# Three-pass split products for the gates and the residual of a recurrent mixer, with a new order of steps

## What was changed

`kh` and `res` now use the same three-pass form as `up`. For that the weights `kh_w` and `pw` are split once, in the set-up, into a rounded half (`_hi`) and the remainder (`_lo`), and in every layer of every stream `u` is split by a copy on ScalarE (`u_hi`) and a subtraction on VectorE (`u_lo`). The halves share the buffers `x_hi` and `x_lo` with the split of the normalised values. The product `pw` of layer 0 stays plain fp32. All four strings of `ORDER` and the table `LATE` are replaced (the strings are left out below).

```diff
--- before.py
+++ after.py
@@ -298,16 +298,16 @@
 STREAMS = 2 * NCH
 
 ORDER = {
...
-           "300032101221223212332332",
...
+           "330303331330120210102111",
...
 }
-LATE = {"pe": (0, 9, 0, 4), "act": (0, 5, 0, 0), "dve": (0, 3, 0, 1), "pool": (0, 0, 0, 0)}
+LATE = {"pe": (0, 2, 10, 13), "act": (0, 0, 5, 8), "dve": (0, 1, 4, 8), "pool": (0, 0, 2, 2)}
 DVE_RELU = 1
 
 
@@ -338,6 +338,8 @@
             step("act", "pw_out")
             norm(0, 1)
             step("act", "n1")
+        step("act", "u_hi", i)
+        step("dve", "u_lo", i)
         step("pe", "kh", i, j=0)
         step("pe", "kh", i, j=1)
         step("act", "g_cand", i)
@@ -394,7 +396,8 @@
 
 
         pw = sb("pw", [D, LAYERS, D])
-        kh_w = sb("kh_w", [D, LAYERS, 2 * D])
+        pw_hi, pw_lo = sb("pw_hi", [D, LAYERS, D], F32R), sb("pw_lo", [D, LAYERS, D], F32R)
+        kh_hi, kh_lo = sb("kh_hi", [D, LAYERS, 2 * D], F32R), sb("kh_lo", [D, LAYERS, 2 * D], F32R)
         w1_hi, w1_lo = sb("w1_hi", [D, LAYERS, HID], F32R), sb("w1_lo", [D, LAYERS, HID], F32R)
         w2 = sb("w2", [D, LAYERS, HT, D])
         ident = sb("ident", [D, D])
@@ -451,11 +454,12 @@
                     act.wait_ge(loaded, 16 * len(loads))
                     for i in range(LAYERS):
                         op = nc.scalar.activation(w1_hi[:, i, :], w132[:, i, :], ACT.Copy, scale=ln2g[:, i:i + 1])
-                    op.then_inc(hi_done, 1)
-                    nc.scalar.activation(kh_w[:, 0, :], f32[:, 0, :], ACT.Copy)
+                    nc.scalar.activation(pw_hi[:], pw[:], ACT.Copy)
+                    op = nc.scalar.activation(kh_hi[:, 0, :], f32[:, 0, :], ACT.Copy)
                     act.wait_ge(folded, 1)
                     for i in range(1, LAYERS):
-                        nc.scalar.activation(kh_w[:, i, :], kh_ps[i][:, 0:2 * D], ACT.Copy)
+                        op = nc.scalar.activation(kh_hi[:, i, :], kh_ps[i][:, 0:2 * D], ACT.Copy)
+                    op.then_inc(hi_done, 1)
 
                 @block.vector
                 def _(dve):
@@ -464,6 +468,10 @@
                     for i in range(LAYERS):
                         stt(out=w1_lo[:, i, :], in0=w132[:, i, :], scalar=ln2g[:, i:i + 1],
                             in1=w1_hi[:, i, :].bitcast(F32), op0=ALU.mult, op1=ALU.subtract)
+                    tt(pw_lo[:], pw[:], pw_hi[:].bitcast(F32), ALU.subtract)
+                    tt(kh_lo[:, 0, :], f32[:, 0, :], kh_hi[:, 0, :].bitcast(F32), ALU.subtract)
+                    for i in range(1, LAYERS):
+                        tt(kh_lo[:, i, :], kh_ps[i][:, 0:2 * D], kh_hi[:, i, :].bitcast(F32), ALU.subtract)
                     dve.wait_ge(folded, 1)
                     biases = bias_ps[:, 2:2 * LAYERS].rearrange("p (i k) -> p i k", k=2)
                     nc.vector.tensor_copy(take_b[:, 1:], biases[:, :, 0])
@@ -510,8 +518,8 @@
             w.fm = sems(f"s{q}_feature_major")
             w.m0 = sems(f"s{q}_m_normed")
             w.n1 = sems(f"s{q}_u_normed")
-            w.x_hi_done = sems(f"s{q}_normed_hi")
-            w.x_lo_done = sems(f"s{q}_normed_lo")
+            w.x_hi_done = sems(f"s{q}_u_hi_then_normed_hi")
+            w.x_lo_done = sems(f"s{q}_u_lo_then_normed_lo")
             w.dw0 = sems(f"s{q}_dw_first")
             w.dw = sems(f"s{q}_dw_taps")
             w.res = sems(f"s{q}_res")
@@ -605,19 +613,16 @@
                         nc.tensor.matmul(main, pw[:, 0, :], w.u[:], start=True, stop=True).then_inc(w.pw, 1)
                     elif kind == "kh":
 
-                        if i == 0:
-                            pe.wait_ge(w.n1, it + 1)
-                        else:
-                            pe.wait_ge(w.dw, (e + 1) * (TAPS - 1) + 1)
+                        pe.wait_ge(w.x_lo_done, e * 2 + 1)
                         to, cols = (side, slice(0, D)) if j else (main, slice(D, 2 * D))
-                        nc.tensor.matmul(to, kh_w[:, i, cols], w.u[:], start=True, stop=True).then_inc(w.kh, 1)
+                        three(to, kh_hi[:, i, cols], kh_lo[:, i, cols], w.x_hi[:], w.x_lo[:]).then_inc(w.kh, 1)
                     elif kind == "res":
 
                         pe.wait_ge(w.cand_done, e + 1)
-                        nc.tensor.matmul(main, pw[:, i, :], w.u[:], start=True, stop=True).then_inc(w.res, 1)
+                        three(main, pw_hi[:, i, :], pw_lo[:, i, :], w.x_hi[:], w.x_lo[:]).then_inc(w.res, 1)
                     elif kind == "up":
                         if j < 2:
-                            pe.wait_ge(w.x_lo_done, e + 1)
+                            pe.wait_ge(w.x_lo_done, e * 2 + 2)
                         else:
                             relu_done(pe, w, e, j - 2)
                         cols = slice(j * D, (j + 1) * D)
@@ -668,6 +673,12 @@
                             act.wait_ge(w.m_done, it * (LAYERS - 1) + i)
                         op(w.u[:], w.m[:, TAPS - 1:], ACT.Identity, scale=dw[:, i, TAPS - 1:TAPS], bias=dwb[:, i:i + 1]
                            ).then_inc(w.dw0, 1)
+                    elif kind == "u_hi":
+                        if i == 0:
+                            act.wait_ge(w.n1, it + 1)
+                        else:
+                            act.wait_ge(w.dw, (e + 1) * (TAPS - 1) + 1)
+                        op(w.x_hi[:], w.u[:], ACT.Copy).then_inc(w.x_hi_done, 1)
                     elif kind == "g_cand":
                         act.wait_ge(w.kh, e * 2 + 1)
                         op(w.cand[:], main, ACT.Sigmoid, bias=cand_b[:, i:i + 1]).then_inc(w.gates, 1)
@@ -726,6 +737,9 @@
                             dve.wait_ge(w.res, it * (LAYERS - 1) + i)
                             stt(out=w.cand[:], in0=main, scalar=pwb[:, i:i + 1], in1=w.y[:], op0=ALU.add, op1=ALU.add
                                 ).then_inc(w.total, 1)
+                    elif kind == "u_lo":
+                        dve.wait_ge(w.x_hi_done, e * 2 + 1)
+                        tt(w.x_lo[:], w.u[:], w.x_hi[:].bitcast(F32), ALU.subtract).then_inc(w.x_lo_done, 1)
                     elif kind == "cand":
 
                         dve.wait_ge(w.gates, e * 3 + 1)
@@ -736,7 +750,7 @@
                         dve.wait_ge(w.cand_done, e + 1)
                         tt(w.take[:], w.take[:], w.cand[:], ALU.mult).then_inc(w.take_done, 1)
                     elif kind == "n_lo":
-                        dve.wait_ge(w.x_hi_done, e + 1)
+                        dve.wait_ge(w.x_hi_done, e * 2 + 2)
                         tt(w.x_lo[:], main, w.x_hi[:].bitcast(F32), ALU.subtract).then_inc(w.x_lo_done, 1)
                     elif kind == "scan":
```

More of the change, by code:

```diff
@@ L300 @@
 ORDER = {
-    "pe": "0323133130111201013121230103022201332013100002003010212122322223133003333012201121311112103300301210"
-           "0320212012032223321003310131302233211121103300301021000321022122223203303313303110221321111023100300"
-           "300032101221223212332332",
[L304 to L308, removed]
+    "pe": "0231311302302120222232120132300333310233131020020031000031302010121031211311023000000020322121221232"
+           "2103303303313301121211111203230000030121302212012322322331333331122001121112130330222231102222013210"
+           "330303331330120210102111",
+    "act": "3330002210211232301003000312131221001120300330013102020201321332210301301032021002121130232203030132"
+            "13312121230110300313212101223030231223103233221021003113312232101202113320233132001332211231",
+    "dve": "0231331300023201113210320000013223210110121333000013002001023222302013131321320100111031230022001203"
+            "1323223210120133133123111213003021220213232320230203031012133123101113103222123231230223",
+    "pool": "002211330011220033211233002233110022331122003311",
 }
-LATE = {"pe": (0, 9, 0, 4), "act": (0, 5, 0, 0), "dve": (0, 3, 0, 1), "pool": (0, 0, 0, 0)}
+LATE = {"pe": (0, 2, 10, 13), "act": (0, 0, 5, 8), "dve": (0, 1, 4, 8), "pool": (0, 0, 2, 2)}
 DVE_RELU = 1
```

## What the kernel has to compute

```python
def causal_conv(x, dw_w, dw_b, pw_w, pw_b):
    ...
    y = dw_b
    for j in range(K):                      # K = 4 taps
        y = y + xp[:, j:j + T, :] * dw_w[j]
    return jnp.einsum('btd,ed->bte', y, pw_w) + pw_b

def min_gru(x, fw):                         # h[t] = keep * h[t-1] + take * g(h_x)
    kh = jnp.einsum('btd,ed->bte', x, fw)
    k, h_x = (kh[..., :D], kh[..., D:])
    ...

x = causal_conv(x, conv_dw_w[0], conv_dw_b[0], conv_pw_w[0], conv_pw_b[0])
x = layernorm(x, ln1_g, ln1_b)
x = min_gru(x, f_w[0]) + x
for i in range(L - 1):
    x = layernorm(x, ln2_g[i], ln2_b[i])
    x = mlp(x, mlp_w1[i], mlp_b1[i], mlp_w2[i], mlp_b2[i])
    x = causal_conv(x, conv_dw_w[i + 1], conv_dw_b[i + 1], conv_pw_w[i + 1], conv_pw_b[i + 1])
    x = min_gru(x, f_w[i + 1]) + x
...
```

## Baseline

| what | value |
|---|---|
| median of 3 runs | 2700.3 us |
| profiled execution, its own time | 2701.88 us |
| its span in the profile | 2700.1 us |
| TensorE matmuls busy (whole span) | 2486.2 us, 92% |
| VectorE busy | 2059.2 us, 76% |
| ScalarE busy | 1557.9 us, 58% |
| GpSimd busy | 809.3 us, 30% |
| mean granted TensorE clock | 0.959 of full speed |

### Profiler output for the unedited kernel

One profiled execution on the slowest core, in us unless ns is written; L12 is line 12 of the kernel. 1 busy time (PEld: TensorE's weight loads), 2 busy tenths in 40 slices (PEclk: granted clock), 3 DMA queues, 4 the chain that ended last, 5 costly groups with the idle time before them and its releaser, 6 DMA issues. The chain is left out here.

```text
span 2700.1 us, 41147 instructions
## 1 busy us (share of the span) xinstructions
PE 2486.2 (92%) x12776; PEld 1952.1 (72%) x12776; DVE 2059.2 (76%) x5770; ACT 1557.9 (58%) x3270; POOL 809.3 (30%) x1298
## 2 busy tenths in 40 slices
PE   7999999968989899998989989897988759999997
PEld 7999999955656566565656656564877648888886
DVE  8877777727878777887877778786996657777776
ACT  4333333327777777777777787775664424455553
POOL 2211111113242322324232232321112356633332
PEclk9999999969999999999999999998998879999999
DMA  4333333349000000000000000000122455422221
GB/s 151 105 99 99 99 100 100 99 138 285 1 1 1 1 1 1 1 1 1 1 1 1 1 1 1 1 1 8 48 61 86 130 169 149 143 64 56 65 63 26
DMA packets 122147, 158.99 MB, mean 59 GB/s; under 512 B 14700, under 2 KB 96772, under 8 KB 121040
## 3 DMA queue, kind: packets, MB, share of 16 engines
q1 hardware_dynamic: 111728, 135.25, 17.8%
q0 software_dynamic: 10208, 21.10, 2.3%
HBM read 99.81 MB, written 60.01 MB: 59 GB/s over the span
## 5 line engine op out<-in xcount | busy, mean ns | idle before, releaser
L290 PE MATMUL conv<-x_hi,w_hi 128*128 128x360 f32 (+1 forms) x1120 | 362.0, 323 | 18.4 <-DVE x_lo L238 18.4
L292 PE MATMUL conv<-x_hi,w_lo 128*128 128x360 f32 (+1 forms) x1120 | 362.4, 324 | 0.0
L291 PE MATMUL conv<-x_lo,w_hi 128*128 128x360 f32 (+1 forms) x1120 | 361.9, 323 | 0.0
L563 POOL TENSOR_SCALAR rs_shift<-mv 106x4 f32<-106x4 f32 x192 | 67.6, 352 | 823.8 <-DVE mv L707 822.1
L644 ACT ACTIVATE rows<-ps,rs_shift,rs_r 106x128 f32<-106x128 f32 x768 | 288.8, 466 | 32.5 <-POOL rs_shift L569 32.3
L719 DVE SCALAR_TENSOR_TENSOR u<-m,dw,u 128x424 f32<-128x424 f32 x384 | 252.0, 656 | 53.6 <-ACT u L669 46.3
L577 PE MATMUL ps<-xx_hi,w_hi 128*128 128x424 f32 x512 | 261.6, 511 | 4.8 <-ACT keep L681 1.7
L1516 ACT ACTIVATE tile_silu<-tile_up 128x256 f32<-128x256 f32 x320 | 122.9, 384 | 235.4 <-PE tile_up L1592 235.4
L613 PE MATMUL ps<-u,kh_w 128*128 128x424 f32 x512 | 233.4, 560 | 14.9 <-ACT u L659 14.5
L1504 POOL DMA_INDIRECT out<-tile_out,tile_rows x160 | 157.6, 985 | 266.6 <-DVE tile_out L1556 241.9
L290 PEld LDWEIGHTS conv<-x_hi,w_hi 128*128 128x128 f32 x1120 | 212.0, 189 | 18.4 <-issue 18.4
(11 more groups left out here) (228 smaller groups left out, 6425.6 us busy)
## 6 DMA issues: line engine op xcount, KB each, us to landing
x_stage<-in_x SPq DMA_DIRECT2D x144, 360.0 KB, 3.1
tile_rows<-rows_by_slot SPq DMA_DIRECT2D x160, 130.0 KB, 2.2
e<-rows_by_token SPq DMA_DIRECT2D x106, 130.0 KB, 2.7
rows_by_slot<-pad_row SPq DMA_DIRECT2D x1, 10790.0 KB, 45.1
rows_by_slot<-pad_row SPq DMA_DIRECT2D x1, 10010.0 KB, 74.8
rows_by_token<-base_rows SPq DMA_DIRECT2D x26, 264.0 KB, 4.3
rows_by_token<-xn_rows SPq DMA_DIRECT2D x26, 256.0 KB, 2.7
e<-in_e SPq DMA_DIRECT2D x3, 1152.0 KB, 8.7
```

The costliest lines, as they stand in the source:

```text
L290: nc.tensor.matmul(out, w_hi[:, j, w, :], v_hi, start=first, stop=False)
L291: nc.tensor.matmul(out, w_hi[:, j, w, :], v_lo, start=False, stop=False)
L292: mm = nc.tensor.matmul(out, w_lo[:, j, w, :], v_hi, start=False, stop=last)
```

## A guess before measuring

The prediction took TensorE as the limit, busy 1043 of 1100 us. Its terms, 46 saved less 6 idle, 3 set-up and 4 fill and drain, gave 33 us less: 2667 us, range 2645 to 2692.

## On the chip

The edit cost 2.1% of the run time.

The changed kernel takes 2757.35 us (median of 4 runs, 2754.24 to 2762.43) against 2701.06 us for the kernel before beside it: a ratio of 1.021, 95% interval 1.0195 to 1.0225, so 56 us slower. The prediction was 2667 us.

What follows compares the result with a forecast made beforehand.

Steps and rivals of the forecast that it cites:

- The change saves 46 us on TensorE, the bounding engine, and 33 of them come through.: Mixer: 256 gate and 96 residual products in three passes, 0.13 us less each, 46 us less TensorE work; net 33.
- The order costs only 4 us of fill and drain.: Mixer's start and end: streams 2 and 3 lag by 10 and 13 TensorE steps, losing about 4 us.
- The split steps cost 0.53 and 0.59 us each and hide under TensorE but for 6 us.: Before the gates: 128 ScalarE copies and 128 VectorE subtractions, 0.53 and 0.59 us each; TensorE's idle grows 6 us.
- The set-up grows by 3 us.: Set-up: splitting the weights adds about 3 us, from 1536 more columns on VectorE and a later start.
- The rival of the forecast: Split steps before both gates stall TensorE 1.7 us more per layer (54 us), about 2715 us; chance of slower 0.09.

## Looking back

### Why the prediction was wrong

It forecast 2667 us; the kernel takes 2757. **The main cause is the new order of the steps:** the kernel before with only its order tables exchanged, all products and steps as they were, took 2745.6 us against 2701.0, so 44.6 of the 56 us. The products and their split make up the other 12. A second pair says nearly the same: with three passes and the split steps left out (a zero tile in place of the lower half of `u`), the kernel took 2696.5 us in the old order and 2735.4 in the new one, 38.9 us more. Of the 90 us between forecast and result, 41 lie in the order (forecast to cost 4, measured 44.6) and 49 in the products and their split (forecast to gain 37, measured to lose 12 in that order).

- *The change saves 46 us on TensorE, the bounding engine, and 33 of them come through.* This step failed. The length of a product was right (0.58 us, or 0.67 behind a group of transposes, against 0.71 for a plain one), but with three passes and no split step, in the order of the kernel before, the kernel took 2696.5 us: 4.5 us less (in its trace, of its fastest run, the mixer is 8.7 us shorter). TensorE was busy 95% of the steady stretch, and still its work alone was not what set the turn; the hand-overs between four engines that each run a fixed sequence count too. Its busy time per turn fell from 150.0 to 146.3 us and not by the 5.7 us of the sum, and of these 3.7 us 2.5 became waiting (idle time per turn 8.2 to 10.7 us). The counter-test agrees: with TensorE's instructions untouched and one ScalarE activation in place of four per normalisation (three of four token groups then get the statistics of the first), the same order ran 41 us faster. The Trainium skill, "Perfetto Trace Analysis", section "Identifying the Most-Contended Engine", warns that the busy share of matmuls is no good measure of how close TensorE is to its limit; these two runs agree that it is not, 4.5 against 41 us at a share of 95%. The counter-test shows it once more: with the same products, TensorE's busy time fell by 3.0 us a turn, of which the clock explains at most 1.6.
- *The order costs only 4 us of fill and drain.* This step failed too, and it is the one behind the slowdown: inside a turn the new tables were priced at nothing, without a reason. With the tables alone exchanged a turn grew from 158.1 to 162.7 us (37 us over eight), TensorE's idle per turn from 8.2 to 14.2, its wait for the normalised rows from 30.5 to 64.6 us of 1100 (5.2 of the 6.0 us more idle per turn), and fill and drain by 9 us in place of 4: the last four stream-turns end within 23.3 us of each other in the changed kernel, within 11.4 before.
- *The split steps cost 0.53 and 0.59 us each and hide under TensorE but for 6 us.* The lengths were right (563 and 590 ns measured), the hiding was not: in the new order, leaving them out made the kernel 22.0 us faster (2757.4 to 2735.4), while the three passes by themselves gained 10.2 (2745.6 to 2735.4). So the idea of the change lost 11.8 us in that order, without the order's own cost.
- *The set-up grows by 3 us.* The pair of traces does not show it (the mixer's first TensorE step comes at 590.3 us, before at 590.5). Over all traces it starts at 588.9 us on average in the four kernels with plain products and at 594.5 in the four that split the weights, two of which also fill a zero tile, with 3 to 8 us between the earliest and the latest of each four. A few us fit these traces; they do not fix the number.
- *The rival of the forecast: 2715 us, from a stall of 1.7 us per layer by the split in front of the gates.* The size of the stall was near (idle per layer grew by 8.6/4 = 2.2 us), its cause mostly another: 6.0 of the 8.6 us per turn are there with the order alone, with no split step in the kernel. The clock added to it: in the changed kernel 119 of 1100 us ran at half clock, with plain products in the new order 65, before 58.

What makes the new order worse inside a turn is shown in part only. As an estimate by the order tables, with 0.71 us for a plain product, 0.58 for three passes, 0.43 and 0.36 for the two groups of transposes, in the tables of the kernel before TensorE has on average 5.5 us of other work between turning a stream's tokens for the statistics and needing the normalised rows, in the new tables 5.1, and 4.9 once the gate products are shorter. The measured waits for the rows, 30.5, 64.6 and 65.7 us of 1100, go the same way, and so do those of three passes in the old order (5.3 us of other work, 38.8 us of waiting) and of the third order named below (5.3 and 47.8). Shortening the rows' step by itself brought the gap between the orders from 44.6 to 30.1 us, with less time at half clock as well. The other 30 us, of which about 11 are fill and drain, were not traced to one step; which of the four engines' tables does the harm was not run. With all the work of the change kept and a third set of tables, the kernel takes 2703.7 us, so the tables alone are worth 54 us; whether three passes with their split beat plain products when both have equally good tables was not run and stays open.

### What to carry to other kernels

In a kernel whose engines all run fixed, interleaved sequences, an engine that shows as 95% busy need not be the limit: before counting a saving on it whole, price it as if the gap before its next hand-over grew by the same amount. A change that brings new arithmetic and a new order is two changes; run the new order with the old arithmetic first, since that comparison carried 45 of 56 us here. And when a step gets shorter, look for a wait that it used to cover, here the normalisation of another stream.

### What the runs showed of the hardware that was not expected

- Half-clock time depended on products and order together: 58 of 1100 us for the old order with plain products and with three passes alike, 65 for the new order with plain products, 119 and 116 for the new order with three passes, with and without the split steps, 87 for the third order with all the work of the change. With the normalisation in one activation it was 38 in the old order and 31 in the new one, though TensorE idles more in the latter than in the kernel before (9.7 against 8.2 us a turn): idle time as a whole does not set it. At half clock the step between two passes is 0.35 us in place of 0.19. Per turn TensorE's busy time fell by only 1.5 us (148.5 to 147.0) from the plain to the three-pass kernel in the new order where 5.7 were saved; 8.2 us more of each turn were at half clock, which loses at most half of them, so up to 4.1 of the missing 4.2.
- One activation over 106 x 512 elements took 776 ns, where four over 106 x 128 keep ScalarE for about 1.5 us (1.51 us from 1061.71 in the kernel before).
